# Experts of a vision tower: tokens gated in pairs ahead of the up-projection, three sets of PSUM banks

**Trace summary.** The page is one execution under the profiler, slowest core; times in us unless marked ns, Lnnn a source line. Parts: engine busy times, 40 slices in busy tenths (PEclk is TensorE's granted clock), DMA queues, the critical chain, the costliest instruction groups (busy, mean ns, idle before and its releaser), DMA issues.

```text
span 664.6 us, 11358 instructions; the slowest of 8 cores (650.9 to 664.6 us)
## 1 busy us (share of the span) xinstructions
PE 523.4 (79%) x4076; PEld 285.3 (43%) x4076; DVE 394.2 (59%) x759; ACT 311.6 (47%) x688; POOL 287.3 (43%) x262
## 2 busy tenths in 40 slices
PE   0875957659595796765589999999978789799886
PEld 0432434324242343355547575767653333233332
DVE  2623647576574975867653857668677684244342
ACT  3655547274554522324223666757765433234232
POOL 0064452716431120112311454534546567565866
PEclk9988979798797986957675999999987899799999
DMA  8930041230000000020001000100523462577542
GB/s 248 327 133 0 2 127 29 100 124 6 1 1 1 1 2 0 1 77 1 0 0 66 0 3 1 33 1 1 138 88 91 118 157 62 138 198 185 166 131 94
DMA packets 23096, 47.48 MB, mean 71 GB/s; under 512 B 8064, under 2 KB 8320, under 8 KB 22016
## 3 DMA queue, kind: packets, MB, share of 16 engines
q1 hardware_dynamic: 23040, 46.75, 24.5%
HBM read 43.46 MB, written 1.18 MB: 67 GB/s over the span
## 4 chain that ended last, share of the span: by engine, by line
PE 25%; DVE 8%; DMA 6%; issue 5%; POOL 4%; ACT 3%; SPq 1%; POOLq 0%; DVEq 0%; ACTq 0%
DMA d_gate_slots<-gate_lines 6%; PE bank L1423 4%; PE bank L1996 4%; PE bank L1491 3%; PE bank L1437 3%; PE bank L2011 3%; PE bank L1418 3%; POOL d_more_hidden L1946 2%; POOL d_hidden L1946 2%; PE bank L1412 1%; PE bank L1459 1%; ACT d_silu L1963 1%; SPq L1916 1%; PE bank L1009 1%; DVE d_more_hidden L2047 1%
## 5 line engine op out<-in xcount | busy, mean ns | idle before, releaser
L1996 PE MATMUL bank<-h,d_wsb 64*128 64x512 f32 x352 | 95.8, 657 | 18.5 <-DVE d_hidden L2047 10.2
L1963 ACT ACTIVATE d_silu<-bank 128x512 f32<-128x512 f32 x88 | 52.4, 597 | 99.1 <-PE bank L1996 98.3
L1946 POOL TENSOR_TENSOR d_more_hidden<-d_more_hidden,d_gate_slots 128x512 f32<-128x512 f32 x56 | 71.8, 1300 | 45.5 <-DMA d_gate_slots<-gate_lines 25.6
L550 PE MATMUL bank<-a_wt,a_csb 64*64 64x512 f32 x256 | 45.7, 726 | 52.1 <-POOL a_wt L272 51.2
L1242 POOL TENSOR_TENSOR c_pr<-c_pr,c_rsum 128x512 f32<-128x512 f32 x48 | 50.5, 1055 | 77.6 <-DVE c_rsum L1625 77.6
L1327 ACT ACTIVATE c_pr<-bank,c_mx 128x128 f32<-128x128 f32 (+1 forms) x128 | 52.4, 420 | 47.4 <-DVE c_mx L1618 47.4
L619 DVE TENSOR_TENSOR a_prod<-bank,a_q 128x512 f32<-128x512 f32 x64 | 43.7, 686 | 43.1 <-PE bank L528 42.9
L387 ACT ACTIVATE a_wbc<-bank 128x512 f32<-128x512 f32 x64 | 34.6, 592 | 73.0 <-PE bank L550 73.0
L2047 DVE TENSOR_TENSOR d_more_hidden<-d_silu,bank 128x512 f32<-128x512 f32 x56 | 38.2, 684 | 50.0 <-ACT d_silu L1963 50.0
L1996 PEld LDWEIGHTS bank<-h,d_wsb 64*128 64x128 f32 x352 | 29.9, 195 | 67.0 <-DVE d_more_hidden L2047 28.5
L627 DVE TENSOR_TENSOR a_vw<-bank,a_wbc 128x512 f32<-128x512 f32 x64 | 43.3, 677 | 24.2 <-ACT a_wbc L387 18.3
(11 more groups left out here) (238 smaller groups left out, 1141.5 us busy)
## 6 DMA issues: line engine op xcount, KB each, us to landing
d_gate_slots<-gate_lines SPq DMA_DIRECT2D x64, 256.0 KB, 7.9
a_x<-in_x SPq DMA_DIRECT2D x4, 2048.0 KB, 12.3
a_early<-in_x SPq DMA_DIRECT2D x3, 2048.0 KB, 28.1
d_gate_slots<-gate_lines SPq DMA_DIRECT2D x40, 84.0 KB
a_early<-in_x SPq DMA_DIRECT2D x4, 512.0 KB, 10.6
h<-c_ft SPq DMA_DIRECT2D x16, 128.0 KB, 5.6
d_gate_slots<-gate_lines SPq DMA_DIRECT2D x16, 88.0 KB
d_gate_slots<-gate_lines SPq DMA_DIRECT2D x8, 172.0 KB
```

Of the source, the lines that this page charges most:

```text
L550: last = nc.tensor.matmul(dst[out_rows, :], csb[rows, a:a + 64], WT[t % 2][rows, :], start=True, stop=True)
L1946: nc.gpsimd.tensor_tensor(hidden_rows, hidden_rows, GATE[n], ALU.mult).then_inc(S["hg_ready"], 1)
L1963: nc.scalar.activation(SG[k][:], pH1[k][:], ACT.Silu).then_inc(S["silu_ready"], 1)
L1996: last = nc.tensor.matmul(dst[:], wsb[rows, cols], F2[u][rows, :], start=True, stop=True)
```

**Starting point.**

- median of 3 runs: 667.52 us
- profiled execution, its own time: 666.46 us
- span of its slowest core / of all cores: 664.6 / 650.9 to 664.6 us
- granted TensorE clock, mean of that core: 0.88
- TensorE / VectorE / ScalarE / GpSimd busy: 79 / 59 / 47 / 43%
- first matmul of the experts: 490.6 us
- router's last copy of logits: 516.5 us
- 545 to 661.5 us: TensorE / GpSimd busy: 102.03 / 81.84 of 116.5 us
- shortest up-projection matmul (352 instructions): 589 ns
- SiLU, product, gating: mean of one: 0.60, 0.69, 1.3 us
- gate broadcast of 256 KB, issue to landing: 7.8 us (median)

**Computes.**

```python
flat = _rmsnorm(x, ln2_w).reshape(-1, Cx)                # C = 64
probs = softmax(flat @ router_w.T)                       # 8 experts
tp, ti = top_k(probs, 2)
tp = tp / (sum(tp) + 1e-9)
weights = sum(tp[..., None] * one_hot(ti, NE))           # zero for six of eight experts
for e in range(NE):                                      # every expert runs over every token
    hh = silu(flat @ w1[e].T) * (flat @ w3[e].T)         # hidden width 170
    out = out + weights[:, e:e + 1] * (hh @ w2[e].T)
return x + out
```

**Modification.** For one-expert units the gate is applied to the tokens ahead of w3 instead of after the product, which gives the same sum. For the eight one-expert units, a DMA now broadcasts the gates of two experts into one tile, one on rows 0 to 63 and one on 64 to 127; GpSimd multiplies the doubled tokens by it in place, four units ahead of use; w3 reads the gated half, w1 the plain other half. The halves of w1 and w3 thus swap in every other of these units. Tails are gated after the product as before. A step has 7 slots and 7 broadcasts in place of 11 and 16; rows of the tail slots that no broadcast writes are cleared once. The gates' stores are 4 a group in place of 8. Up-projections rotate over three sets of banks; the transposes of the sums go to the other half of the bank of the sums. The wait for bank sets is `freed_by`. The store of a group's output is issued later among the loads.

```diff
+    pH1, pH3 = [banks[0], banks[1], banks[3]], [banks[5], banks[7], banks[6]]
     pY = [banks[2], banks[4]]
-    pT = banks[3]
+    AHEAD = 4
     TOGETHER = 4
     ALONE = 4
+    def own(t, n):
+        return n % 2 if t == 0 else (UNITS * t + n) % 3
     def third(t, n):
-        return 0 if t == 0 and n <= ALONE else (UNITS * t + n) % 2
+        return 0 if t == 0 and n <= ALONE else own(t, n)
+    def freed_by(t, n):
+        g = UNITS * t + n
+        return g if t == 0 and n <= ALONE else g - 1 if t == 0 or g == UNITS + 1 else g - 2
+    def slot_experts(k):
+        return TAIL_EXPERTS[k] if k < TAILS else [2 * (k - TAILS), 2 * (k - TAILS) + 1]
...
         def load_gates(t):
             s, i = t // 2, t % 2
+            if t == 0:
+                sp.wait_ge(S["gates_cleared"], 2)
             if i == 0:
-                sp.wait_ge(S["gates_stored"], 128 * (s + 1))
-            for n in range(UNITS):
-                wait(sp, "hg_ready", UNITS * (t - 1) + n + 1)
-                experts = unit_experts(n)
-                height = TAIL if n < len(TAIL_EXPERTS) else 128
-                for k, e in enumerate(experts):
-                    line = gate_lines[s, i, 4 * e:4 * e + 4, :].rearrange("q p -> (q p)")
-                    end = 128 if k + 1 == len(experts) else height * (k + 1)
-                    sp.dma_start(GATE[n][height * k:end, :],
-                                 line.unsqueeze(0).broadcast_to([end - height * k, 512])).then_inc(gate_loaded[n], 16)
+                sp.wait_ge(S["gates_stored"], 64 * (s + 1))
+            for k in range(GATE_SLOTS):
+                if k < TAILS:
+                    wait(sp, "hg_ready", TAILS * (t - 1) + k + 1)
+                else:
+                    wait(sp, "hidden_mm", UNITS * (t - 1) + TAILS + 2 * (k - TAILS) + 2)
+                experts = slot_experts(k)
+                height = TAIL if k < TAILS else 64
+                lines = gate_lines[s, i, 4 * experts[0]:4 * experts[-1] + 4, :].rearrange("(e q) p -> e (q p)", q=4)
+                sp.dma_start(GATE[k][0:height * len(experts), :],
+                             lines.unsqueeze(1).broadcast_to([len(experts), height, 512])).then_inc(gate_loaded[k], 16)
...
+        def gate_tokens(t, k):
+            u = t % 4
+            if k == TAILS:
+                pool.wait_ge(f_loaded[u], 8 * (t - u) + 32)
+            pool.wait_ge(gate_loaded[k], 16 * (t + 1))
+            nc.gpsimd.tensor_tensor(GATE[k], F2[u][:], GATE[k], ALU.mult).then_inc(S["xg_ready"], 1)
         def step(t, u):
             for n in range(UNITS):
-                if has(t):
-                    gate(t, n)
+                if n < TAILS and has(t):
+                    gate_tail(t, n)
+                later, m = divmod(n + AHEAD, UNITS)
+                if has(t + later) and m >= TAILS and (m - TAILS) % 2 == 0:
+                    gate_tokens(t + later, TAILS + (m - TAILS) // 2)
                 yield
...
         def hidden(t, u, n):
-            wait(pe, "hh_ready", UNITS * t + (n if t == 0 and n <= ALONE else n - 1))
+            wait(pe, "hh_ready", freed_by(t, n))
+            if t == 1 and n == 0:
+                pe.wait_ge(attention.signals["yt_ready"], 2 * GROUPS)
+                pe.wait_ge(attention.signals["rl_ready"], GROUPS)
             cols = slice(128 * n, 128 * n + 128)
-            for rows, dst in ((slice(0, 64), pH1[k]), (slice(64, 128), pH3[third(t, n)])):
-                last = nc.tensor.matmul(dst[:], wsb[rows, cols], F2[u][rows, :], start=True, stop=True)
+            above, below = slice(0, 64), slice(64, 128)
+            if n < TAILS:
+                gate_rows, up_rows, gated = above, below, F2[u]
+            else:
+                pair, below_gated = divmod(n - TAILS, 2)
+                pe.wait_ge(S["xg_ready"], EXPERTS // 2 * t + pair + 1)
+                gate_rows, up_rows = (above, below) if below_gated else (below, above)
+                gated = GATE[TAILS + pair]
+            nc.tensor.matmul(pH1[own(t, n)][:], wsb[gate_rows, cols], F2[u][gate_rows, :], start=True, stop=True)
+            last = nc.tensor.matmul(pH3[third(t, n)][:], wsb[up_rows, cols], gated[up_rows, :], start=True, stop=True)
             last.then_inc(S["hidden_mm"], 1)
         def down(t, n):
             if n == 0:
-                wait(pe, "ys_ready", t - 1)
-            pe.wait_ge(S["hg_ready"], g + 1)
+                wait(pe, "out_ready", t - 1)
+            if n < TAILS:
+                pe.wait_ge(S["hg_ready"], TAILS * t + n + 1)
+            else:
+                pe.wait_ge(S["hh_ready"], g + 1)
...
         def transpose_sums(t):
             pe.wait_ge(S["ys_ready"], t + 1)
-            wait(pe, "out_ready", t)
-            if t == 0:
-                pe.wait_ge(attention.signals["yt_ready"], 2 * GROUPS)
             for h in range(2):
-                last = nc.tensor.transpose(pT[:, 128 * h:128 * h + 128], YS[:, 128 * h:128 * h + 128], ident)
+                last = nc.tensor.transpose(pY[t % 2][:, 256 + 128 * h:384 + 128 * h], YS[:, 128 * h:128 * h + 128], ident)
```

More of the change, by code:

```diff
@@ L58 @@
 TAIL_EXPERTS = [list(range(e, min(e + PER_TAIL, EXPERTS))) for e in range(0, EXPERTS, PER_TAIL)]
-UNITS = len(TAIL_EXPERTS) + EXPERTS
+TAILS = len(TAIL_EXPERTS)
+UNITS = TAILS + EXPERTS
+GATE_SLOTS = TAILS + EXPERTS // 2
 D_W = columns(("w13", UNITS * 128), ("w2", UNITS * 64))
@@ L1834, in experts_tiles @@
     wsb = tile("wsb", [128, D_W["end"]])
-    gates = tile("gate_slots", [128, UNITS, 512])
+    gates = tile("gate_slots", [128, GATE_SLOTS, 512])
     return {
         "weights": wsb, "silu": [tile(f"silu{k}", [128, 512]) for k in range(2)],
-        "gate_slots": [gates[:, n] for n in range(UNITS)],
+        "gates": gates, "gate_slots": [gates[:, n] for n in range(GATE_SLOTS)],
         "more_hidden": [tile(f"more_hidden{k}", [128, 512]) for k in range(8)],
@@ L1852, in experts_phase @@
     flat, gate_rows, res, ident = (attention.tiles[n] for n in ("flat", "gate_rows", "residual", "ident"))
-    pH1, pH3 = banks[0:2], [banks[5], banks[7]]
+    pH1, pH3 = [banks[0], banks[1], banks[3]], [banks[5], banks[7], banks[6]]
     pY = [banks[2], banks[4]]
-    pT = banks[3]
-    names = ("weights_loaded hidden_mm silu_ready hh_ready hg_ready w2_mm "
+    names = ("weights_loaded gates_cleared hidden_mm silu_ready hh_ready hg_ready xg_ready w2_mm "
              "gates_stored ys_ready yt_mm out_ready").split()
     S = {n: sem("d_" + n) for n in names}
-    gate_loaded = [sem(f"d_gate_loaded{n}") for n in range(UNITS)]
+    gate_loaded = [sem(f"d_gate_loaded{n}") for n in range(GATE_SLOTS)]
+    AHEAD = 4
     TOGETHER = 4
@@ L1873, in has @@
         return 0 <= t < STEPS
+    def own(t, n):
+        return n % 2 if t == 0 else (UNITS * t + n) % 3
     def third(t, n):
-        return 0 if t == 0 and n <= ALONE else (UNITS * t + n) % 2
-    def unit_experts(n):
-        return TAIL_EXPERTS[n] if n < len(TAIL_EXPERTS) else [n - len(TAIL_EXPERTS)]
+        return 0 if t == 0 and n <= ALONE else own(t, n)
[4 more added lines that the diff above has]
+        return TAIL_EXPERTS[k] if k < TAILS else [2 * (k - TAILS), 2 * (k - TAILS) + 1]
     def sync(sp):
@@ L1898, in store_gates @@
             sp.wait_ge(attention.signals["gt_rows_ready"], s + 1)
[L1899 to L1902, removed]
+            for b in range(4):
+                sp.dma_start(gate_lines[s, :, :, 32 * b:32 * b + 32].rearrange("i r c -> r i c"),
+                             gate_rows[s][32 * b:32 * b + 32, :].rearrange("r (i c) -> r i c", i=2)).then_inc(S["gates_stored"], 16)
         def load_gates(t):
             s, i = t // 2, t % 2
+            if t == 0:
+                sp.wait_ge(S["gates_cleared"], 2)
             if i == 0:
-                sp.wait_ge(S["gates_stored"], 128 * (s + 1))
-            for n in range(UNITS):
-                wait(sp, "hg_ready", UNITS * (t - 1) + n + 1)
-                experts = unit_experts(n)
-                height = TAIL if n < len(TAIL_EXPERTS) else 128
-                for k, e in enumerate(experts):
-                    line = gate_lines[s, i, 4 * e:4 * e + 4, :].rearrange("q p -> (q p)")
-                    end = 128 if k + 1 == len(experts) else height * (k + 1)
-                    sp.dma_start(GATE[n][height * k:end, :],
-                                 line.unsqueeze(0).broadcast_to([end - height * k, 512])).then_inc(gate_loaded[n], 16)
+                sp.wait_ge(S["gates_stored"], 64 * (s + 1))
[9 more added lines that the diff above has]
+                             lines.unsqueeze(1).broadcast_to([len(experts), height, 512])).then_inc(gate_loaded[k], 16)
         def store(s):
@@ L1929, in sync @@
             load_gates(2 * s + 1)
+            if s > 0:
+                store(s - 1)
             if s + 1 < GROUPS:
@@ L1934, in sync, with gate_tail @@
                 load(s + 2, s % 2)
-            store(s)
+        store(GROUPS - 1)
         sp.wait_ge(out_stored[0], 16 * GROUPS)
     def gpsimd(pool):
```

(25 more changed lines are left out.)

**Forecast.** From about 517 us the experts, bound by TensorE, own the kernel: 667.5 - 12 (banks) - 15 (gates) + 5 (row halves) + 2 (gain hidden by the causal stage) = 647.5, with fewer clock dips 645 us, 80% range 635 to 658.

**Effect.** Run time went up by 15.1%.

The kernel became slower: 768.57 us (median of 4 runs, 767.59 to 769.23) against 668.09 us, a ratio of 1.151, 95% interval 1.1485 to 1.1535. The forecast was 645 us.

What follows compares the result with a forecast made beforehand.

Steps and rivals of the forecast that it cites:

- A pair's gate was given some 14 us from the freeing of its slot to its use, against a landing of 8: Experts' gate loads: ten units, some 14 us, lie between slot freed and TensorE's use; landing takes 8.
- The gates' waits, 15 us off: Experts: GpSimd waits 25.6 us for gate loads, TensorE's down-projections 18.2 for GpSimd; the change takes 15 of 18 off.
- The banks, 12 us off: Experts' up-projections: a third bank set ends waits for SiLU and product, 0.64 us in each of 19 groups, 12 us.
- The swapped row halves, 5 us back: Experts on TensorE: swapped order makes matmuls find their half busy, 0.11 us each, some 45 times, adding 5 us.
- The wait for the router's last logits, priced at nothing: Experts' start: new wait for logits copied at 516.5 us meets unit 11 at 516.7 us and costs nothing.
- The way to the other side: Experts: late loads stop all of TensorE, 25.6 us of waits for 18.2, row order eats banks' gain: about 675 us.
- The clock: Whole kernel: fewer clock dips after stalls bring the forecast from 647.5 to 645 us.
- The sum: Whole kernel: 667.5 - 12 - 15 + 5 + 2 = 647.5 us; with fewer clock dips, 645.

**Why the prediction was wrong.**

The forecast was 645 us from 667.5, and the kernel took 768.57. The main cause is the shape of the new broadcasts. One DMA fetched the gates of two experts from a source of 2 x 64 x 512, and only about two of the sixteen DMA engines carried it: 13.2% of the engines, 51 GB/s, 5.0 us for 256 KB. A step's seven broadcasts took 25.7 us to issue and 32.6 us to land; the sixteen of the kernel before were issued in 7.25 us and, at the 216 GB/s seen there, need some 13 us (an estimate). With each expert fetched by a DMA of its own, 64 or 42 repetitions outermost, and everything else as changed, the kernel took 651.35 us (0.9768 of the kernel before, 0.9752 to 0.9785). With the 2 x 64 shape alone put on the eight one-expert broadcasts of the kernel before, at equal bytes and issues, it took 884.92 us. The Trainium skill states the rule, in "DMA: Bandwidth & Descriptors", section "Why a DMA increments its semaphore by 16 and not by 1": the number of engines is the largest one up to 16 that divides the slowest dimension, other than 1, of both sides. By that rule 2 x 64 rows get two engines and 3 x 42 three; the trace agrees, with shares of 0.13 and 0.19.

Point by point:

- **A pair's gate was given some 14 us from the freeing of its slot to its use, against a landing of 8.** This is the step that failed. The landing was taken from 128 x 512 broadcasts and given to one of another shape, and fewer bytes and fewer issues were counted as less work. The two pairs on the chain that ended last landed 18.6 and 20.4 us after their issue. Each took 5.0 us, one after another, behind the tails' broadcasts and in a queue that also holds tokens, gate stores and output: the loads of a step took 32.6 us, and the step took 33.5 (19.6 before, 16.2 with the broadcasts split).
- **The gates' waits, 15 us off.** Mechanism right where the loads are fast, size too large: with split broadcasts and two sets of banks, the down-projections' 18.2 us of waits for GpSimd were gone, but the stretch from the experts' first product to their last sums shrank only from 167.2 to 156.6 us, by 10.6 us, and a start 10.6 us later took that back (665.75 us). No run shows where the rest went.
- **What it costs at the start** was missing from the sum. The first gating of tokens stood ahead of the causal attention's softmax products in GpSimd's queue. It waited 20.76 us for the first gates in the changed kernel, and the next softmax product started behind it, at 493.25 us; with split broadcasts it waited 10.3 us. The experts' first product came 20.6 us late (493.28 to 513.90 us). With the first pair gated one turn later and the broadcasts split, the first product was at 495.64 us and the kernel took 643.52 us (0.9617 of the kernel before, 0.9586 to 0.9648): 8 to 10 us better than the split alone (8.3 us by the last sums in the profiles, some 10 by the ratios).
- **The banks, 12 us off.** Right in kind, a little small: three sets against two, with split broadcasts, were worth 14.4 us (651.35 against 665.75), and a group of four units with its down-projections took 5.60 against 6.34 us, 0.74 where 0.64 was forecast.
- **The swapped row halves, 5 us back.** Wrong: they cost nothing that can be seen. With two sets of banks, two swapping units took 1.91 us from their first matmul to the down-projections (608.92 to 610.83 us), as two units without swap did in the kernel before (627.22 to 629.13). The 0.11 us came from subtracting a shortest duration (0.59 us) from a first pair's (0.70), but the first matmul of a run takes 0.69 us by itself and its partner starts 0.01 us behind. The timeline of the changed kernel in a run with a swap of halves:

```profile
613.95 0.69 PE L2031 MATMUL bank<-h,d_wsb 64*128 64x512 f32 x1
...
613.96 0.69 PE L2032 MATMUL bank<-d_gate_slots,d_wsb 64*128 64x512 f32 x1
...
614.49 0.59 PE L2031 MATMUL bank<-h,d_wsb 64*128 64x512 f32 x1
...
614.49 1.01 PE L2032 MATMUL bank<-d_gate_slots,d_wsb 64*128 64x512 f32 x2
...
614.92 0.59 PE L2031 MATMUL bank<-h,d_wsb 64*128 64x512 f32 x1
```

  The next unit's matmuls start at 614.92 us, 0.43 after the instructions before them, the pitch between matmuls that follow each other on one half.
- **The wait for the router's last logits, priced at nothing,** cost TensorE 0.8 us, once.
- **The way to the other side** was named rightly, gated tokens ahead of the up-projections so that a late load stops all of TensorE (77.7 us of waits for GpSimd's gated tokens), but priced at 675 us, with the waits of the old loads.
- **The clock.** It was forecast that fewer stalls mean fewer dips, worth 2.5 us. With split broadcasts the granted clock was 1.00 from 545 to 646.5 us, 0.97 before in the same stage, and 0.77 in the changed kernel, where TensorE stands still for up to 13.3 us at a time. It was lower where TensorE stalled more; how much of the time each dip cost was not measured, and in the changed kernel the loads set the pace.
- **The sum.** With the broadcasts split and the first pair gated later, the kernel took 643.52 us, near the 645 of the forecast. That is in part luck: the banks gave more than their term, the gates less, and the 5 us for the swapped halves were never paid.

**What to carry to other kernels.**

Fewer bytes and fewer issues do not make a merged broadcast cheaper. Look at the outermost dimension of both sides: here two or three lines, outermost, broadcast to many rows, ran on two or three DMA engines, and the profile showed a DMA share near 2/16 or 3/16 (0.13, 0.19) with 51 or 74 GB/s. Where two stages share an engine's queue, put the product that waits for a first load behind the other stage's work, not ahead of it; here that was worth 8 to 10 us.

**What the runs showed of the hardware.**

- Bandwidth by engines used: two engines 51 to 52 GB/s, three 74, against 216 GB/s in a stretch of mostly 128-row broadcasts.
- A queue that issues such DMAs back to back is held up itself: one issue took 5.00 us where sixteen of the old ones took 7.25. Others behind them suffer too: the output's 256 KB stores, whose shape is that of before, took 14.5 us from issue to landing (median) against 2.4 in the kernel before and 3.2 with split broadcasts.
- Matmuls on the two row halves of TensorE whose order swaps from unit to unit keep a pitch of 0.43 us per pair of instructions at a granted clock of 1.00; two units took 1.91 us with the swap and without it.
